# Two layers of attention and feed-forward on one core: the seam between the layers is rescheduled

### What does this kernel compute?

```python
x = layernorm(x + attn0(x))   # 4 batches of 512 tokens x 256; 16 query heads, 4 kv heads of 16, softmax
x = layernorm(x + ffn0(x))    # see below
x = layernorm(x + attn1(x))   # 16 heads, gated slot attention, o = (rms-normed o * w) * silu(g), then o @ Wo
x = layernorm(x + ffn1(x))    # Hadamard turns around a silu-gated product

def ffn0(x):                  # fp8 e4m3 rounding of both operands, bf16 results
    gate = gelu(qdot(x, w_gating[0]))      # 256 -> 1024
    up   = qdot(x, w_gating[1])            # 256 -> 1024
    return qdot(gate * up, w_linear)       # 1024 -> 256

def qdot(x, w): return jnp.dot(x.astype(e4m3), w.astype(e4m3), preferred_element_type=bf16)

def attn1(x):                 # per head: q, k (64), v, g (128), s (64 slots)
    ...                       # two linear recurrences over tokens, done here in 4 chunks of 128
    o = o * rsqrt(mean(o*o) + 1e-5) * g_norm_weight
    return (o * g * sigmoid(g)) @ Wo       # 2048 -> 256
```

### Which lines change?

On TensorE the down product of batches 2 and 3 goes by row blocks: for each hidden block k, four products (one for each token chunk), all accumulating in banks 6 and 7. Those of batch 2 stand between the gate and up products of batch 3, and a gelu of batch 3 waits only for the block that it writes over. The scores and the token turns of the first pair stand ahead of it. On VectorE the norm steps of batch 3 come before the second-layer input's low part and the rounding of batch 2's hidden activations; the low part of weight part 6 comes ahead of the residual. The f16 copy of the output weight is cut into two halves within the first pair, and POOL waits for the last weight part before it writes the remainder. The two late norms come ahead of the last low part of batch 0.

```diff
@@ names and semaphores @@
+ down0_part
@@ -387,6 +387,7 @@
 
             gain_power(0)
             pool.wait_ge(wo_hi_ready, 1)
+            pool.wait_ge(w1_split, PAIRS)
             nc.gpsimd.tensor_tensor(w_out1[:, 1], wo_raw, w_out1[:, 0], ALU.subtract).then_inc(wo_split, 1)
             with pool.Fori(1, PAIRS) as p:
                 gain_power(p)
@@ -474,7 +475,9 @@
                 nc.scalar.copy(xt_b16.rearrange("p k t -> p (k t)"), ps[:, bank, :].bitcast(bf16)).then_inc(xt_b16_ready, 1)
 
             def act_gelu(f, m):
-                if f:
+                if f == BATCH - 1 and m < FT - 1:
+                    act.wait_ge(down0_part, m + 1)
+                elif f:
                     act.wait_ge(down0_done, f)
                 nc.scalar.activation(hid[:, m * T:(m + 1) * T], gate_up[:, m, 0], ACT.Gelu_apprx_tanh).then_inc(gelu_ready, 1)
 
@@ -566,7 +569,7 @@
                                                     scale=-1.0, accum_out=total[:, g:g + 1])
                     last.then_inc(pv_ready, 1)
 
-            def act_pair(it, p, j, nxt, before, turn_x=None, last_pair=False):
+            def act_pair(it, p, j, nxt, before, turn_x=None, last_pair=False, wo_high=None):
 
                 if turn_x:
                     turn_x()
@@ -578,7 +581,7 @@
                     act_squares1(it - 1, (2, 3))
                 if nxt:
                     nxt[1]()
-                if not before:
+                if not before and not wo_high:
                     act_keep_tokens(it, j)
                 if nxt:
                     nxt[2]()
@@ -592,16 +595,18 @@
                     act_keep_o(it - 1, p - 1)
                 if nxt:
                     nxt[5]()
+                    if wo_high:
+                        wo_high(0)
                     nxt[6]()
+                    if wo_high:
+                        wo_high(1)
                 if not last_pair:
                     act_keep_tokens(it + 1, 1 - j)
 
-            def act_batch(b, more, after_first=None):
+            def act_batch(b, more, wo_high=None):
 
                 it = b * PAIRS
-                act_pair(it, 0, 0, act_project_steps(it + 1, 1), False)
-                if after_first:
-                    after_first()
+                act_pair(it, 0, 0, act_project_steps(it + 1, 1), False, wo_high=wo_high)
                 with act.Fori(0, PAIRS // 2 - 1) as half_p:
                     p = half_p * 2 + 1
                     act_pair(b * PAIRS + p, p, 1, act_project_steps(b * PAIRS + p + 1, 0), True)
@@ -643,9 +648,9 @@
             first = act_project_steps(0, 0)
             act_w1_high(PAIRS - 2)
             act_turn_x(0)
+            act_w1_high(PAIRS - 1)
             first[0]()
             first[1]()
-            act_w1_high(PAIRS - 1)
             act_xt_b16(BATCH - 1, 4)
             act_tail_round(0)
             act_tail_round(1)
@@ -656,11 +661,15 @@
                     act_tail_round(m + 2)
             for step in first[2:]:
                 step()
-
-            def act_wo_high():
+            act_keep_tokens(0, 0)
+
+            def act_wo_high(n):
+                half_w = slice(n * (H1 * C // 2), (n + 1) * (H1 * C // 2))
                 act.wait_ge(gnorm_folded, 1)
-                act.wait_ge(w1_split, PAIRS)
-                nc.scalar.copy(w_out1[:, 0], wo_raw).then_inc(wo_hi_ready, 1)
+                act.wait_ge(w1_split, PAIRS - 1)
+                last = nc.scalar.copy(w_out1[:, 0, half_w], wo_raw[:, half_w])
+                if n:
+                    last.then_inc(wo_hi_ready, 1)
 
             act_batch(0, True, act_wo_high)
             with act.Fori(1, BATCH - 1) as b:
@@ -862,19 +871,19 @@
                     round_hid(f - 1, 1)
                     multiply(f - 1, 6)
                     multiply(f - 1, 7)
+                    w1_low(PAIRS - 2)
                 front_residual(f)
-                if turn_x:
-                    turn_x()
                 statistics()
                 variance()
                 if turn_x:
-                    round_hid(f - 1, 2)
+                    turn_x()
                 elif f:
                     multiply(f - 1, 4)
                     multiply(f - 1, 5)
                 normalise()
                 round_x(f)
                 if turn_x:
+                    round_hid(f - 1, 2)
                     round_hid(f - 1, 3)
                 elif f:
                     round_hid(f - 1, 1)
@@ -942,8 +951,9 @@
 
             last = BATCH - 1
             enter_ffn0(last, lambda: dve_turn_x(0))
-            tail_residual(last - 1)
             for r in range(FT // 2):
+                if r == FT // 2 - 1:
+                    tail_residual(last - 1)
                 multiply(last, 2 * r)
                 multiply(last, 2 * r + 1)
                 round_hid(last, r)
@@ -1104,9 +1114,9 @@
                              lambda: dve_turn_x(b + 1))
                     variance1(it + (PAIRS - 1))
                     norm_and_gate(it + (PAIRS - 1), 1, range(NCH))
-                    keep_o_low(it + (PAIRS - 1), PAIRS - 1)
                     if late:
                         late()
+                    keep_o_low(it + (PAIRS - 1), PAIRS - 1)
                     residual1(b)
                     statistics, variance, _ = after_attention(b)
                     statistics()
@@ -1171,12 +1181,11 @@
             first[1]()
             first[2]()
             running_sum_second(0, 0)
+            mask_scores(0, 0)
             tail_residual(last)
             first[3]()
             first[4]()
-            mask_scores(0, 0)
             inverse_sum(0)
-            w1_low(PAIRS - 2)
 
             def late_norms():
                 layer_norm(dve, tail_norm(last - 1), x[:, last - 1], x[:, last - 1])
@@ -1454,6 +1463,17 @@
                         pe.wait_ge(consts_loaded, 4 * 16)
                     project_out0(b)
 
+            def tail_down0(f, k):
+                if k == 0:
+                    pe.wait_ge(res_ready, primed((front_norm(f + 1) if f < BATCH - 1 else tail_norm(f - 1)) + 1))
+                if k % 2 == 0:
+                    pe.wait_ge(hid_r_ready, f * (FT // 2) + (k // 2 + 1))
+                for c in range(NCH):
+                    at_k = k * T + c * TOK
+                    last = nc.tensor.matmul(ps[:, 6 + c // 2, (c % 2) * C:(c % 2 + 1) * C], hid[:, at_k:at_k + TOK],
+                                            w_lin0[:, k, :], start=(k == 0 and c % 2 == 0), stop=(k == FT - 1 and c % 2 == 1))
+                last.then_inc(down0_done if k == FT - 1 else down0_part, 1)
+
             def tail_up0(m):
                 if m >= 2:
                     pe.wait_ge(tail_rounded, m - 1)
@@ -1632,7 +1652,7 @@
                 else:
                     nxt[0]()
                     nxt[1]()
-                    if not before:
+                    if not before and free:
                         free()
                         turn_tokens(it, j)
                     nxt[2]()
@@ -1742,7 +1762,8 @@
 
             def pe_batch(b, more):
                 it = b * PAIRS
-                pe_pair(it, 0, pe_project_steps(it + 1, 1), False, free=lambda: pe.wait_ge(res_ready, primed(2 * BATCH + b)))
+                pe_pair(it, 0, pe_project_steps(it + 1, 1), False,
+                        free=(lambda: pe.wait_ge(res_ready, primed(2 * BATCH + b))) if b else None)
                 with pe.Fori(0, PAIRS // 2 - 1) as half_p:
                     p = half_p * 2 + 1
                     for n in range(2):
@@ -1763,26 +1784,28 @@
             turn_x(0)
             xt_kept(0)
             pe.wait_ge(w1_split, 2)
-            for step in first[:3]:
-                step()
+            first[0]()
+            first[1]()
             turn_x_b16(BATCH - 1, 4)
-            pe.wait_ge(hid_r_ready, (BATCH - 1) * (FT // 2))
-            pe.wait_ge(res_ready, primed(front_norm(BATCH - 1) + 1))
-            down0(BATCH - 2, 0)
-            down0(BATCH - 2, 1)
+            first[2]()
             pe.wait_ge(xt_b16_ready, BATCH)
-            for m in range(FT):
+            tail_up0(0)
+            for m in range(1, FT):
                 tail_up0(m)
+                tail_down0(BATCH - 2, m - 1)
+            tail_down0(BATCH - 2, FT - 1)
+            pe.wait_ge(tail_rounded, FT - 1)
+            scores1(0, 0)
+            for k in range(FT - 2):
+                tail_down0(BATCH - 1, k)
             first[3]()
             first[4]()
-            pe.wait_ge(hid_r_ready, BATCH * (FT // 2))
-            pe.wait_ge(res_ready, primed(tail_norm(BATCH - 2) + 1))
-            down0(BATCH - 1, 0)
-            down0(BATCH - 1, 1)
+            tail_down0(BATCH - 1, FT - 2)
+            tail_down0(BATCH - 1, FT - 1)
+            pe.wait_ge(tail_rounded, FT)
+            turn_tokens(0, 0)
             first[5]()
             first[6]()
-            pe.wait_ge(tail_rounded, FT)
-            scores1(0, 0)
             for b in range(BATCH):
                 pe_batch(b, b < BATCH - 1)
             pe_last_pair()
```

(4 more changed lines are left out.)

### What does the profiler show before the change?

How to read it: one execution, slowest core, us unless ns; L and a number is a source line. 1 busy time by engine, 2 the same in 40 slices (tenths; PEclk the granted TensorE clock), 3 DMA queues, 4 the chain that set the end, 5 groups by cost and what they waited for, 6 DMA issues and landing times.

```text
span 1198.5 us, 23803 instructions
## 1 busy us (share of the span) xinstructions
PE 1098.4 (92%) x8776; PEld 698.0 (58%) x8776; DVE 859.8 (72%) x1712; ACT 618.2 (52%) x1859; POOL 90.1 (8%) x64
## 2 busy tenths in 40 slices
PE   5757989887779999989999999999999999999998
PEld 2522233334447676856667776767776766666665
DVE  3776467776758888568888658888658888566446
ACT  3776887874445555235555335555335555433332
POOL 1100000000121101011010101010101010100001
PEclk9889999998889999989999999999999999999999
DMA  2411000110200000000000000000002000000000
GB/s 70 199 36 67 1 31 25 56 63 0 89 1 1 0 0 1 1 19 1 0 0 17 3 1 1 1 0 12 7 1 77 0 0 36 1 19 1 35 35 36
DMA packets 7839, 28.21 MB, mean 24 GB/s; under 512 B 1632, under 2 KB 2656, under 8 KB 6880
## 3 DMA queue, kind: packets, MB, share of 16 engines
q1 hardware_dynamic: 7776, 27.35, 6.3%
HBM read 21.05 MB, written 2.10 MB: 19 GB/s over the span
## 4 chain that ended last, share of the span: by engine, by line
PE 71%; DVE 13%; issue 9%; ACT 5%; DMA 1%; POOL 0%; POOLq 0%; DVEq 0%; ACTq 0%
PE ps L1503 13%; PE ps L1488 10%; PE ps L1666 7%; PE ps L1799 6%; PE ps L1617 5%; PE ps L1810 3%; PE ps L1600 3%; PE ps L1516 2%; PE ps L1528 2%; PE ps L1575 2%; DVE region_b_sb L1025 2%; PE ps L1340 2%; PE ps L1611 2%; PE ps L1590 2%; PE ps L1551 1%
## 5 line engine op out<-in xcount | busy, mean ns | idle before, releaser
L1503 PE MATMUL ps<-region_a_sb 128*128 (+1 forms) x768 | 187.8, 383 | 5.5 <-ACT region_b_sb L523 5.5
L1488 PE MATMUL ps<-region_a_sb 128*128 128x512 f16 x576 | 133.5, 384 | 12.6 <-ACT region_b_sb L514 7.3
L458 ACT ACTIVATE region_b_sb<-ps 128x1024 f32<-128x1024 f32 x128 | 123.3, 1026 | 26.4 <-PE ps L1330 26.3
L529 ACT ACTIVATE region_b_sb<-ps 128x256 f32<-128x256 f32 x128 | 51.8, 405 | 132.7 <-PE ps L1503 132.7
L1503 PEld LDWEIGHTS ps<-region_a_sb 128*128 128x128 f16 x768 | 72.9, 99 | 76.9 <-issue 7.3
L981 DVE RECIPROCAL region_b_sb<-region_b_sb 128x512 f32<-128x512 f32 x32 | 107.3, 3353 | 1.1
L1488 PEld LDWEIGHTS ps<-region_a_sb 128*128 (+1 forms) x576 | 56.3, 99 | 74.9 <-issue 16.5
L386 POOL TENSOR_TENSOR region_b_sb<-region_b_sb,half_sb 128x8 f32<-128x8 f32 x32 | 52.4, 1636 | 581.5 <-DVE region_b_sb L986 581.5
L554 ACT ACTIVATE region_a_sb<-ps 128x128 f32<-128x128 f32 x256 | 66.9, 284 | 41.9 <-PE ps L1617 41.9
L565 ACT ACTIVATE region_b_sb<-ps,region_b_sb 128x64 f32<-128x64 f32 x256 | 77.8, 335 | 15.7 <-DVE region_b_sb L1063 14.5
L1666 PE MATMUL ps<-w_out_sb,region_b_sb 128*128 128x256 f16 x768 | 85.8, 273 | 0.0
(11 more groups left out here) (182 smaller groups left out, 2035.9 us busy)
## 6 DMA issues: line engine op xcount, KB each, us to landing
w_out_sb<-in_w_all SPq DMA_DIRECT2D x16, 448.0 KB, 4.1
xs_sb<-x_sb SPq DMA_DIRECT2D x8, 512.0 KB, 3.4
region_b_sb<-in_w_ff SPq DMA_DIRECT2D x3, 1024.0 KB, 4.7
region_b_sb<-in_x_t SPq DMA_DIRECT2D x4, 512.0 KB, 3.5
x_sb<-in_x SPq DMA_DIRECT2D x1, 2048.0 KB, 7.8
region_b_sb<-in_w_out SPq DMA_DIRECT2D x1, 2048.0 KB, 9.1
region_a_sb<-in_w_ug SPq DMA_DIRECT2D x1, 2048.0 KB, 8.3
out_x<-x_sb SPq DMA_DIRECT2D x3, 512.0 KB, 2.6
```

The source lines that it names most:

```text
L458: nc.scalar.activation(probs[:, s % 4], ps[:, 2 * (s % 2):2 * (s % 2) + 2, :], ACT.Exp).then_inc(exp_done, 1)
L1488: last = nc.tensor.matmul(ps[:, bank, :], columns_of(w, k, p, n * 128, 128), xp[:, k, :], start=(i == 0), stop=(i == len(products) - 1))
L1503: last = nc.tensor.matmul(ps[:, c % 2, :], xp[:, k, c * TOK:(c + 1) * TOK], columns_of(w, k, p, QKS, VG), start=(i == 0), stop=(i == len(p ...
```

### What were the times without the change?

| what | us |
|---|---|
| median of 3 runs (lowest, highest) | 1201.27 (1199.53, 1201.85) |
| profiled execution, its span | 1200.36, 1198.5 |
| busy: TensorE (PE), VectorE (DVE), ScalarE (ACT), GpSimd (POOL) | 1098.4, 859.8, 618.2, 90.1 |
| norm of batch 3 at the seam: statistics begin (DVE L249), second rounding ends (DVE L813) | 279.71, 286.73 |
| last fp8 rounding of the hidden activations ends (DVE L842) | 310.92 |
| last gelu of the first layer ends (ACT L479) | 306.63 |
| last values product before the first pair ends (PE L1503) | 319.27 |
| load of the output weight issued, fold on POOL begins, lasts (L325, L382) | 316.82, 326.01, 4.41 |
| low part of the weight of part 6 (DVE L847, at 324.92) | 1.96 |
| key states of the first pair begin (DVE L1022) | 326.80 |
| first pair of batch 0: next projection ends (PE L1488), ScalarE's f16 copy of the output weight begins, lasts | 344.44, 346.48, 3.60 |
| pair 1 of batch 0: projection begins (PE L1488), third values product begins (PE L1503) | 341.69, 362.20 |
| pair 1 of batch 1: the same two | 538.83, 549.68 |
| pair 1 of batch 1: squares done and gains asked for (DVE L986), head outputs kept (ACT L539) | 542.07, 551.29 |
| pair 1 of batch 0, DVE L954 (at 361.17); the same in batch 1 | 1.72; 0.42 |
| end of batch 0: DVE idle before keeping the last low part (L1004 at 507.06), the two late norms | 10.36, from 508.20 to 517.16 |

### What happened to the run time?

Change in run time: -1.5%.

The changed kernel takes 1183.11 us (median of 4 runs, 1182.74 to 1183.63), the kernel before 1201.56 us in the same series. The ratio is 0.9847, with a 95% interval of 0.983 to 0.9864.

What follows compares the result with a forecast made beforehand. The prediction took a chain of waits between TensorE, ScalarE and VectorE as the bound, no engine being full, with TensorE's idle setting the end. 7.6 + 1.5 + 4.9 + 7.35 = 21.3 us off 1201.3 gives 1180 us, range 1174.5 to 1186.

Steps and rivals of the forecast that it cites:

- The late norms: First pair of batch 1, projection to first values product: 15.06 us becomes 7.71, norms fitting VectorE's 10.36 us idle; 7.35 us gained.
- The copy: Pair 1 of batch 0: the copy's 7.31 us of idle goes; 9.65 us are there, 4.9 us kept.
- give-back: Pair 1: GpSimd's remainder ends about 14.7 us in, ScalarE wants it at 12.5, VectorE's clip may be held; 4.8 us returned.
- The seam: Batch 2's rounding and down product leave the chain; first pair begins near 313 us instead of 320.58; 7.6 us gained.
- inside the first pair: Token turns (1.1 us) and the 1.96 us low part are gone ahead of the key states; 1.5 us gained.
- the start of the gates: At the seam: gate products begin near 286.5 us instead of 294.00, without the 2.3 us rounding and 5.1 us down product.
- wait about 1.4 us there for the last gate: At the seam, ahead of the first pair: TensorE waits about 1.4 us, without scores to fill it.
- slower interleaved gate products: At the seam: stated reason for a smaller gain, if gate products interleaved with down products run slower; no size given.
- the feared series of product, copy, gelu and down block: Gate blocks at the seam: about 3.4 us each instead of 1.45 (16 us); part of the 1204 us case; slower 0.01.

### Why was the prediction right, and where a step of it missed?

The forecast was 1180 us (1174.5 to 1186) against 1201.3; measured are 1183.1 against 1201.6, so 18.5 us gained of 21.3 forecast. By the stretches of the traces behind the unchanged start it is 19.4 us.

**The main cause.** The change took waits off TensorE in three places, and no work off any engine. The late norms out of the way of the next batch gave 7.35 us, the output weight's copy out of ScalarE's way gave 5.2 us, and the reordering of the seam and of the first pair behind it gave 7.2 us. With the norms alone put back the kernel took 1189.6 us, and the stretch over the output projection of batch 0 was 7.0 us longer; with the copy alone put back in one piece it took 1187.3 us, and the second pair of heads of batch 0 (pair 1) was 5.3 us longer; with the down blocks alone put ahead of the gate products the seam was 3.4 us longer.

Part of these gains is TensorE's clock and not idle time. With the norms put back, 4.75 of the 7.0 us are idle; in the other 2.3 the same 372 instructions took 43.0 us at a mean granted clock of 0.93, instead of 40.8 at 1.00. The forecast took this in without naming it, as its price was the difference of two whole batch boundaries of the trace, one with the norms and one without.

**The late norms: right in size.** The forecast was 7.35 us, from one batch boundary with the norms (15.06 us from projection to first values product) and one without (7.71 us), because 9.0 us of norms fit into 10.36 us of VectorE's idle. The boundary now takes 7.71 us, and VectorE's idle there is 1.49 us.

**The copy: right, with its give-back.** The forecast was that 9.65 us of disturbance go, and that 4.8 us come back, because GpSimd's 8 us remainder (the low part of the output weight) now starts later inside the pair, and ScalarE or VectorE's clip of 0.4 us may be held until it ends. Measured is a gain of 5.2 us, of 4.9 forecast; the clip took 4.58 us instead of 0.42. With the remainder cut to a sixteenth the clip took 0.42 us and the pair 4.1 us less, as short as an undisturbed pair. ScalarE waited 1.67 us for the remainder too, and no run tells its share from the clip's. The clip's hold agrees with the Trainium skill, "SBUF — State Buffer", section "SBUF: two separate sides": VectorE and GpSimd share a pair of ports, which one instruction holds to its end, and the other engine's instruction is blocked. The Trainium skill names for VectorE both the instructions in a two-port mode and, against a GpSimd instruction that reads SBUF, those with two SBUF inputs; the second fits another form of the clip, with one of its two limits in a column of SBUF, which took 4.85 us beside the remainder. That the clip ends with the remainder is measured (351.04 and 350.75 us); that ports are the reason, no run here shows.

**The seam: the step that was mis-sized.** The forecast had the gate products near 286.5 us and the first pair near 313, a gain of 7.6 us; with 1.5 us more inside the first pair that makes 9.1 us, and 7.2 were measured. Inside the first pair, from projection to projection, the forecast held (21.11 us before, 19.52 after, 1.6 gained). What missed is the start of the gates: counted from VectorE's last copy of the encodings, in code that was not changed (265.76 us before, 267.59 after), 20.7 us by the forecast, 22.0 in the traces. The forecast took a rounding and the down product out of the chain ahead of the gates and had no term for the first pair's projection, which stands there on TensorE too. But by moving the norm ahead of the second layer's low part, the change lengthened TensorE's idle ahead of it from 2.41 to 4.23 us, and the granted clock stood at 0.50 to 0.52 for the next 3 us: twelve products in 4.42 us, 2.75 at the higher clock, so 1.7 us. VectorE had the norm's output ready at 286.28 us, and TensorE, still on these products, took it at 287.80; by these rows about 1.4 us (an estimate) reach the gates.

The rest, 0.7 us, is behind the gates: from there to the first pair it took 27.2 us, and 26.5 were forecast. The forecast had TensorE wait about 1.4 us there for the last gate. It waited 3.29 us, for the residual of batch 2 on VectorE, and its 24 down products then took 4.14 us, at a granted clock of 0.50 for the first 2 us.

The prediction named slower interleaved gate products as the reason for a smaller gain. They weren't: on TensorE a pair of gate and up blocks came each 1.30 us (291.73, 293.03, 294.33 us), where it was 1.43 before, and the gelus kept their pace of 1.42 to 1.43 us. The wait of each gelu on its down block cost nothing, so the feared series of product, copy, gelu and down block, which would have been a slower kernel, did not come.

**What is argued only.** That the higher clock alone would have brought the 1.4 us to the end was tried: eight products in the idle ahead of the projection. But the clock fell nevertheless, and the seam stayed at 49.08 us. So the slow projection is read from the clock rows, and what would have kept the clock up stays open. That a slow projection does reach the end of the seam is seen in another trace: with the remainder cut short, and the same code at the seam, the two rows are

```profile
284.75 5.05 PE L1508 MATMUL ps<-region_a_sb 128*128 128x512 f16 x12 [6.82 <-issue]
...
306.47 4.46 PE L1473 MATMUL ps<-region_b_sb 128*128 128x256 bf16 x24 [3.29 <-DVE x_sb L826]
```

The twelve products took 0.63 us longer and the 24 down products 0.32 us longer than in the changed kernel, and the seam 0.80 us longer (49.87 us). No run went the other way, to a faster projection.

Nor does a run take the norm order back alone. The interleaving accounts for 3.4 of the seam's 6.8 us, and the rest is left to the reordering by subtraction. Part of it is clock again: with the down blocks in one piece ahead of the gates their 32 products took 3.66 us, where the kernel before, at a granted clock of 0.50 for the first 2 us, needed 5.13.

### What carries over to other kernels?

When an engine sits idle for as long as a block of work lasts, look which block behind it on the same engine's list has its inputs already: two norms moved by one place in VectorE's list gave 7.35 us, about a third of it because TensorE no longer ran slowly behind the wait. Before shifting a long GpSimd instruction, list the VectorE instructions beside it that read only SBUF; one of 0.4 us can last as long as the other still has to run. And when a reordering makes TensorE wait longer, look for what follows at the lower clock and give it a term: here 1.7 us in twelve products.

### What did the runs show of the hardware that was not expected?

**The hold shows in the other direction too.** In the kernel before, GpSimd's fold of the output weight began while a VectorE instruction with both inputs in SBUF was running (timeline, both rows of before):

```profile
324.92 1.96 DVE L847 SCALAR_TENSOR_TENSOR region_a_sb<-w_out_sb,region_a_sb 128x1792 f16<-128x1792 f32 x1
...
326.01 4.41 POOL L382 TENSOR_SCALAR region_b_sb<-region_b_sb,gnorm_sb 128x4096 f32<-128x4096 f32 x1 [43.09 <-DMA region_b_sb<-in_w_out]
```

In the kernel after nothing of that kind ran beside it:

```profile
321.17 3.69 POOL L382 TENSOR_SCALAR region_b_sb<-region_b_sb,gnorm_sb 128x4096 f32<-128x4096 f32 x1 [37.76 <-DMA region_b_sb<-in_w_out]
```

The fold was 0.72 us longer, and the overlap was 0.87 us (326.01 to 326.88); VectorE's instruction lasted 1.96 us, as it does alone (339.06 us in the kernel after). In both directions it was the instruction that came second that lasted longer. No run was made for this direction alone, so its cause is argued.

**Equal gaps, different clocks.** After 2.41 us of idle the projection ran at the higher level in the kernel before; after 2.38 us, with 1.89 us of products put ahead of it, it ran at the lower (0.50). The Trainium skill, "TensorE: Matmul & The Clock Gate", section "What's actually happening", has a gate with two levels that follows recent activity and isn't tied to the kernel's start; the two levels are in these traces, and the two equal gaps with different clocks fit a gate that follows more than the last gap.

**The unchanged start varies.** Up to the last copy of the encodings the same code took 265.76 to 270.41 us in eight traces, while pairs 2 to 7 of batch 0 took 119.10 to 119.17. With the down blocks ahead of the gates the medians show 1.65 us, and the stretch that was edited 3.44.
